# Residual cross-attention and MLP in fp32 halves: transfers, conversions and projections re-timed, and the first batch's output projection placed in the last attention group

## The diff under test

Five things are done. The conversions, maxima, projections and per-group steps stand at other tiles of the score loop: all 16 maxima by tile 7 and not 9, the own scores and the turned maxima at tile 8 and not 9, ScalarE's and VectorE's share of them at tile 9 and not 10, q taken out at tile 7 or 8 and not 8, 10 or 11. The loads of the next batch's inputs are issued in groups 0 and 1, all of them ahead of the maxima, and none stands between stacks any more. The wide pieces start at tile 4 of the last batch's group 2, not 8. The attended values of batch 0 come back in group 2, and its output projection is computed in group 3 behind tiles 8, 10, 12 and 14, into the four banks `ps_proj` and `ps_max`; the residual x is turned in that group as well, into four buffers. The values' bias bv is added when the attended values are split, for every batch, and the 64 one-column matmuls are gone.

```diff
@@ -239,22 +237,25 @@
-            ends = (2, 3, 5, 7, 8, 10, 12, 14, 14, TILES)
+            ends = (2, 4, 6, 8, 10, 12, 14, TILES)
...
-        turn_at = {(1, 6): (0,), (1, 7): (1,), (1, 11): (2,), (1, 12): (3,), (1, 14): (4,), (1, 15): (5,),
-                   (2, 2): (6,), (2, 3): (7,)}
-        in_hi_at = {(1, 10): (0,), (1, 11): (1,), (1, 12): (2,), (1, 13): (3,), (2, 0): (4,), (2, 2): (5,), (2, 4): (6,), (2, 5): (7,)}
-        in_lo_at = {(1, 10): (0,), (1, 11): (1,), (1, 12): (2,), (1, 13): (3,), (2, 0): (4,), (2, 2): (5,), (2, 4): (6,), (2, 5): (7,)}
+        turn_at = {(1, 3): (0,), (1, 4): (1,), (1, 7): (2,), (1, 8): (3,), (1, 11): (4,), (1, 12): (5,),
+                   (2, 1): (6,), (2, 2): (7,)}
+        in_hi_at = {(1, 5): (0,), (1, 6): (1,), (1, 8): (2,), (1, 9): (3,), (1, 15): (4,), (2, 0): (5,), (2, 2): (6,), (2, 3): (7,)}
+        in_lo_at = in_hi_at
...
         WIDE = C + C * HID // S
-        wide_at = {(2, i): (i - 8,) for i in range(8, TILES)}
-        wide_at.update({(3, i): (i + TILES - 8,) for i in range(WIDE - TILES + 8)})
-        attended_at = {(3, i): (i - 12,) for i in range(12, 12 + C)}
+        WIDE_FROM = 4
+        wide_at = {(2, i): (i - WIDE_FROM,) for i in range(WIDE_FROM, TILES)}
+        wide_at.update({(3, i): (i + TILES - WIDE_FROM,) for i in range(WIDE - TILES + WIDE_FROM)})
+        attended_at = {(3, 2 * c + 1): (c,) for c in range(C)}
+        turn_x_at = {(3, 4): 0, (3, 7): 1, (3, 10): 2, (3, 13): 3}
+        out_project_at = {(3, 8): 0, (3, 10): 1, (3, 12): 2, (3, 14): 3}
@@ -273,11 +274,11 @@
-            even = (0, 2, 3, 4, 6, 7, 8, 10, 11, 12, 14, 15)
-            slots = (range(4, TILES), even, (0, 2, 3, 7, 8, 10, 11, 12, 13, 14, 15, 15), even)[g]
+            slots = ((4, 5, 5, 6, 7, 7, 9, 10, 11, 12, 13, 14), (0, 2, 3, 4, 5, 6, 9, 10, 11, 12, 13, 14),
+                     (0, 2, 3, 5, 6, 7, 9, 10, 11, 12, 13, 15), (0, 2, 3, 4, 5, 6, 9, 10, 11, 12, 13, 15))[g]
...
-        k_at, q_at = (7, 4, 4, 4), (10, 8, 11, 8)
+        k_at, q_at = (6, 4, 4, 4), (8, 7, 8, 7)
@@ -296,6 +297,9 @@
         m_s = ps_max[0][:, P:2 * P]
+        first_x = (turned[:, 0], turned[:, 1], q_f[:, :], qk_f[:, :])
+        first_y = (y_f[:, :], x_t[:, :])
+        first_o = ps_proj + ps_max
@@ -402,38 +406,42 @@
                     more = not (last and g >= 2)
-                    if g == 1 and not last:
-                        for j in range(C):
+                    if g < 2 and not last:
+                        for j in range(C * g, C * (g + 1)):
...
                     if last and g == 2:
-                        for n in range(6):
+                        for n in range(10):
...
                         for j in range(HG):
-                            if g == 1 and j % 2 == 0 and not last:
-                                load(b + 1, C + j)
-                                load(b + 1, C + j + 1)
...
                     if last and g == 2:
-                        for n in range(6, 10):
+                        for n in range(10, 14):
...
+
+                        for j in range(HG):
+                            sp.wait_ge(stacked[1][j], stack_count(b, 3))
+                        for r in range(2):
+                            sp.wait_ge(attn_stored[r], 2 * DMA)
+                        attended(0, 0)
+                        attended(0, 1)
+                        residual(0, 0)
...
-                        for j in range(HG):
-                            sp.wait_ge(stacked[1][j], stack_count(b, g))
-                        for r in range(2):
-                            sp.wait_ge(attn_stored[r], 2 * DMA)
-                        residual(0, 0)
-                        attended(0, 0)
-                        attended(0, 1)
-                        for n in range(10, WIDE):
+                        for n in range(14, 17):
...
                         attended(0, 2)
+                        residual(0, 1)
+                        wide(17)
+                        wide(18)
                         attended(0, 3)
+                        wide(19)
+                        residual(0, 2)
+                        residual(0, 3)
@@ -471,10 +479,7 @@
             expert_bias(0)
-            residual(0, 1)
             store(B - 1, C - 1)
-            residual(0, 2)
-            residual(0, 3)
@@ -560,14 +565,14 @@
                             own_value(b, g)
-                        n = (i + 6) % TILES
-                        if i >= 10:
+                        n = (i + 7) % TILES
+                        if i >= 9:
...
             batches(pool, batch)
-            for n in range(6, SUMS):
+            for n in range(7, SUMS):
@@ -650,7 +655,7 @@
                 wait(act, o_mm, C * b)
-                act.copy(a_hi[:, c], a_raw[:, c % 2]).then_inc(a_hi_made, 1)
+                act.activation(a_hi[:, c], a_raw[:, c % 2], ACT.Identity, bias=bv_col[:, c:c + 1]).then_inc(a_hi_made, 1)
@@ -681,7 +686,7 @@
                     for i in range(TILES):
-                        if i == 10 and maximum:
+                        if i == 9 and maximum:
@@ -702,6 +707,8 @@
                             for c in attended_at.get((g, i), ()):
+                                if c == 0:
+                                    act.wait_ge(small_landed, 4 * DMA)
@@ -709,8 +716,8 @@
                 if n == 0:
-                    act.wait_ge(wide_lo_made, WIDE)
-                    act.wait_ge(den_mm, HG * C * B)
+                    act.wait_ge(y_f_made, C)
+                    act.wait_ge(attn_made, C * B)
@@ -718,10 +725,10 @@
-            def y_high(b, c):
+            def y_high(b, c, y=y_f):
...
                 wait(act, h_mm, KH * b)
-                act.copy(y_hi[:, c], y_f[:, :]).then_inc(y_hi_made, 1)
+                act.copy(y_hi[:, c], y[:, :]).then_inc(y_hi_made, 1)
@@ -740,13 +747,10 @@
-            act.wait_ge(small_landed, 4 * DMA)
+            for c in range(C):
+                y_high(0, c, first_y[c % 2])
             w2_high(0)
-            y_high(0, 0)
-            y_high(0, 1)
             w2_high(1)
-            y_high(0, 2)
-            y_high(0, 3)
@@ -879,13 +883,21 @@
                 dve.wait_ge(a_hi_made, C * b + c + 1)
-                dve.tensor_tensor(a_lo[:, c], a_raw[:, c % 2], f(a_hi[:, c]), ALU.subtract).then_inc(a_lo_made, 1)
+                dve.scalar_tensor_tensor(out=a_lo[:, c], in0=a_raw[:, c % 2], scalar=bv_col[:, c:c + 1], in1=f(a_hi[:, c]),
+                                         op0=ALU.add, op1=ALU.subtract).then_inc(a_lo_made, 1)
...
+
+            def turn_first_x(c):
+
+                dve.wait_ge(x_landed, (P // QUAD) * DMA * (c + 1))
+                if c == 0:
+                    dve.wait_ge(in_lo_made, 2 * C * B)
+                dve.transpose(first_x[c], x_raw[:, :]).then_inc(x_made, 1)
@@ -947,18 +959,17 @@
                             numerator(*after(b, g, -1))
-                        if i == 11 and started:
+                        if i == 10 and started:
...
                             k_low(*nxt2)
-                        if i == 10 and bound:
-                            own_max(*nxt)
...
                             q_low(*nxt2)
-                        if i == 10 and bound:
+                        if i == 9 and bound:
+                            own_max(*nxt)
@@ -972,7 +983,11 @@
                             for c in attended_at.get((g, i), ()):
+                                if c == 0:
+                                    dve.wait_ge(small_landed, 4 * DMA)
                                 attended_low(0, c)
+                            if (g, i) in turn_x_at:
+                                turn_first_x(turn_x_at[g, i])
@@ -980,8 +995,6 @@
                 dve.wait_ge(w2_hi_made, n + 1)
-                if n == 0:
-                    dve.wait_ge(attn_made, C * B)
@@ -994,12 +1007,23 @@
                 wait(dve, y_lo_made, n)
-                dve.scalar_tensor_tensor(out=y_f[:, :], in0=ps_proj[c % 2][:, :], scalar=bias_o[:, c:c + 1],
+                dve.scalar_tensor_tensor(out=y_f[:, :], in0=ps_proj[c % 2][:, :], scalar=bo_col[:, c:c + 1],
...
-            def y_low(b, c):
+            def first_y_out(c):
+
+                dve.wait_ge(o_mm, c + 1)
+                dve.wait_ge(x_made, c + 1)
+                if c == 0:
+                    dve.wait_ge(av_mm, TILES * (C * B - 1) + 2 * HG)
+                    dve.wait_ge(sum_made, sums_of(C * B - 1, 1, HG - 1))
+                wait(dve, y_lo_made, c - 1)
+                dve.scalar_tensor_tensor(out=first_y[c % 2], in0=first_o[c][:, :], scalar=bo_col[:, c:c + 1],
+                                         in1=first_x[c], op0=ALU.add, op1=ALU.add).then_inc(y_f_made, 1)
+
+            def y_low(b, c, y=y_f):
                 dve.wait_ge(y_hi_made, C * b + c + 1)
-                dve.tensor_tensor(y_lo[:, c], y_f[:, :], f(y_hi[:, c]), ALU.subtract).then_inc(y_lo_made, 1)
+                dve.tensor_tensor(y_lo[:, c], y[:, :], f(y_hi[:, c]), ALU.subtract).then_inc(y_lo_made, 1)
```

(77 more changed lines are left out.)

## The program it belongs to

```python
# x, f: (8, 512, 512); 16 heads of 32; HID 2048
query = f + b_self
key   = concatenate([x + b_prev, f + b_self], 1)
q, k, v = query @ Wq + bq, key @ Wk + bk, concatenate([x, f], 1) @ Wv + bv
# each query sees the keys of x up to its batch's length, and its own key of f
weights = softmax([mask(q @ k_x.T), (q * k_f).sum(-1)] * 32 ** -0.5)
attn = weights[..., :-1] @ v_x + weights[..., -1:] * v_f
x = x + attn @ Wo + bo
h = gelu(x @ W1 + b1)
x = x + concatenate([h @ W2 + b2, h @ We[expert] + be[expert]], -1)
```

## Baseline

| | before |
|---|---|
| median of 3 runs | 1941.41 us (1937.86 to 1957.42) |
| the profiled execution: time, span | 1959.29 us, 1957.5 us |
| TensorE matmul busy | 1794.4 us (92%) |
| TensorE weight loads busy | 1305.5 us (67%) |
| VectorE busy | 937.5 us (48%) |
| ScalarE busy | 711.9 us (36%) |
| GpSimd busy | 628.1 us (32%) |
| granted TensorE clock, mean | 0.948 |

### Profiler output for the unedited kernel

One profiled execution on the slowest core, in us unless ns is written; L12 is line 12 of the kernel. 1 busy time (PEld: TensorE's weight loads), 2 busy tenths in 40 slices (PEclk: granted clock), 3 DMA queues, 4 the chain that ended last, 5 costly groups with the idle time before them and its releaser, 6 DMA issues.

```text
span 1957.5 us, 27844 instructions
## 1 busy us (share of the span) xinstructions
PE 1794.4 (92%) x8384; PEld 1305.5 (67%) x8384; DVE 937.5 (48%) x1399; ACT 711.9 (36%) x1258; POOL 628.1 (32%) x489
## 2 busy tenths in 40 slices
PE   6989989989799899898899599999999999999997
PEld 5655646656556556465564178888888888888886
DVE  4566466665766666657657652323232323232311
ACT  3344344443443444434334423332323232323222
POOL 3256456383655663836545610000000000000000
PEclk8999889989999899899898689999999999999999
DMA  6262343342523533425314332212121221212111
GB/s 141 41 127 68 75 82 90 66 104 52 114 63 73 105 84 72 92 64 101 76 46 117 119 92 65 41 47 38 48 36 45 36 49 32 54 27 59 22 26 22
DMA packets 361052, 132.67 MB, mean 68 GB/s; under 512 B 288202, under 2 KB 328138, under 8 KB 360978
## 3 DMA queue, kind: packets, MB, share of 16 engines
q1 hardware_dynamic: 356370, 129.75, 30.6%
q10 hardware_dynamic: 4608, 2.10, 0.4%
HBM read 62.02 MB, written 18.89 MB: 41 GB/s over the span
## 4 chain that ended last, share of the span: by engine, by line
PE 67%; issue 10%; SPq 6%; DMA 5%; DVE 5%; POOL 4%; ACT 1%; POOLq 0%; DVEq 0%; ACTq 0%
PE ps_proj L1121 8%; PE ps_av L1073 6%; PE ps_av L1074 6%; PE ps_av L1075 6%; PE ps_max L1152 5%; PE ps_av L1192 4%; PE ps_proj L1073 3%; DMA stacks<-parts 3%; PE ps_proj L1074 3%; PE ps_proj L1075 3%; PE ps_max L1074 3%; PE ps_score L1074 3%; PE ps_max L1073 3%; PE ps_score L1073 3%; PE ps_max L1075 3%
## 5 line engine op out<-in xcount | busy, mean ns | idle before, releaser
L642 ACT ACTIVATE p_f<-ps_score 128x512 f32<-128x512 f32 x512 | 304.9, 599 | 500.5 <-PE ps_score L1179 430.3
L835 DVE TENSOR_REDUCE m_col<-ps_max 128x1 f32<-128x512 f32 x512 | 331.6, 683 | 274.3 <-PE ps_max L1152 272.4
L537 POOL TENSOR_TENSOR p_sum<-p_sum,p_f 128x512 f32<-128x512 f32 x256 | 339.8, 1358 | 3.5 <-ACT p_f L642 3.5
L1006 DVE TENSOR_TENSOR h_lo<-h_f,h_hi 128x512 fp32r<-128x512 f32 x128 | 88.3, 690 | 479.8 <-ACT h_hi L732 479.7
L1152 PE MATMUL ps_max<-stacks 97*128 97x512 f32 x512 | 200.1, 445 | 99.0 <-DMA stacks<-parts 68.7
L534 POOL TENSOR_TENSOR p_sum<-p_f 128x512 f32<-128x512 f32 x128 | 166.9, 1328 | 253.9 <-PE ps_av L1201 251.7
L1179 PE MATMUL ps_score<-stacks 99*128 99x512 f32 x512 | 217.3, 431 | 27.4 <-ACT p_f L642 27.4
L1121 PE MATMUL ps_proj<-in_hi,w_hi 128*128 128x512 f32 x512 | 213.7, 417 | 11.2 <-POOL in_lo L542 7.6
L1152 PEld LDWEIGHTS ps_max<-stacks 97*128 97x128 f32 x512 | 99.3, 199 | 172.0 <-DVE m_col L835 76.8
L1121 PE MATMUL ps_proj<-in_lo,w_hi 128*128 128x512 f32 x512 | 209.7, 410 | 0.0
L1121 PE MATMUL ps_proj<-in_hi,w_lo 128*128 128x512 f32 x512 | 208.8, 408 | 0.0
(11 more groups left out here) (116 smaller groups left out, 2720.6 us busy)
## 6 DMA issues: line engine op xcount, KB each, us to landing
stacks<-parts SPq DMA_DIRECT2D x384, 128.0 KB
raw<-in_x_dram SPq DMA_DIRECT2D x128, 64.0 KB, 2.3
raw<-in_fside_BxSxS_dram SPq DMA_DIRECT2D x128, 64.0 KB, 2.2
den<-own_scratch SPq DMA_DIRECT2D x128, 64.0 KB, 2.8
attn_scratch<-num SPq DMA_DIRECT2D x32, 256.0 KB, 3.0
x_raw<-in_x_dram SPq DMA_DIRECT2D x128, 64.0 KB, 2.2
a_raw<-attn_scratch SPq DMA_DIRECT2D x32, 256.0 KB, 3.4
we_raw<-in_L_cond_We_dram SPq DMA_DIRECT2D x32, 256.0 KB, 2.8
```

Source lines behind the costliest of these rows:

```text
L537: pool.tensor_tensor(p_sum[:, j], p_sum[:, j], now, ALU.add).then_inc(sum_made, 1)
L642: act.activation(p_f[:, i % FLIGHT], ps_score[i % 2][:, :], ACT.Exp, scale=SCALE).then_inc(p_made, 1)
L835: dve.tensor_reduce(m_col[:, n % C, n // C:n // C + 1], ps_max[n % 2][:, :], AX.X, ALU.max).then_inc(max_made, 1)
L1006: dve.tensor_tensor(h_lo[:, m % 2], h_f[:, :], f(h_hi[:, m % 2]), ALU.subtract).then_inc(h_lo_made, 1)
```

## Measured

Run time went down by 5.0%.

| | before | after |
|---|---|---|
| median of the executions | 1949.41 us (1937.86 to 1966.88, 4) | 1850.39 us (1848.33 to 1861.40, 4) |
| ratio after / before | | 0.9496, 95% interval 0.9406 to 0.9586 |
| profiled execution: time, span | 1959.29 us, 1957.5 us | 1852.25 us, 1850.4 us |
| TensorE matmul busy | 1794.4 us | 1741.3 us |
| VectorE / ScalarE / GpSimd busy | 937.5 / 711.9 / 628.1 us | 911.5 / 712.2 / 623.7 us |

Medians are over all executions; the ratios leave out executions over 1.5% above the fastest of their kernel, which were two of ten with only the loads moved (1974.28 and 1979.31 us) and one of ten with only the transition changed (3870.65 us).

A forecast was written before the change was run, and what follows sets the result against it. TensorE was taken to bound both places, with its idle time and work leaving its queue to be won. 1941 - 25 (loop) - 27 (transition) = 1889 us, taken as 1888, 8 times in 10 between 1850 and 1925.

The forecast's parts named there:

- About 1.2 us off each of 30 stack waits, 35 us: Score loop: stacks issued behind maxima's transfers, now one tile earlier, shorten TensorE's 2.3 us waits by about 1.2 us each, 35 us.
- Packed maxima give back 10 us: Score loop: VectorE's maxima packed into eight tiles, in group 1 beside two transposes, cost 10 us in waits for maxima.
- Net 25 us: Score loop: 35 us off stack waits, less 10 us given back in waits for maxima.
- Transition, 27 us: Transition: 9 us of one-column matmuls, 14 us of projection and some 8 us of ScalarE wait gained, 4 us back; net 27.
- The 9 us of one-column matmuls: Transition: the matmuls between the denominators' end and the first output projection go, 9 us.
- The four blocks of the output projection: Transition: the projection's 48 matmuls move into the last group, where TensorE stood idle; at most 21 us, 14 taken.
- the stop behind ScalarE: Last group: wide pieces begun four tiles earlier shorten TensorE's 9.59 us wait behind ScalarE by some 8 us.
- The way to no gain: Score loop: SyncE's queue and packed tiles lose some 30 us; kernel ends at 1945 us; within 1% 0.13, slower 0.05.
- the packed tiles: Score loop, part of the no-gain case: VectorE's packed tiles make TensorE wait for maxima twice as long in every group.

## Review

### Why the direction was right and the size too small

**The main cause of the 99 us.** Before, the next batch's inputs were loaded, transposed and split so late that the end of group 1 and the start of group 2 stalled in every batch: from group 1's own scores to group 2's TensorE took 35 to 37 us on average (in two traces of the old loop) for 132 matmuls, and in one such interval of 36.2 us the granted clock was 0.86. With the loads, transposes and splits of the change, and everything else as before, the same 132 matmuls took 29.1 us and the kernel 1896.1 instead of 1943.5 us. With the projection thirds closed up as well it took 1886.9, a ratio of 0.9719: 55 us, more than half of the gain. Both halves are needed. Moving the loads without the transposes left the time where it was (0.9973, interval 0.9936 to 1.0010): the 4.3 us wait for stacks went, a wait of 1.8 us for late splits came in its place, the clock stayed low, and the interval shrank by about 1 us. The transposes cannot come earlier without the loads that they read, and with half of the loads issued behind the stacks VectorE waited 56.6 us for its inputs and the kernel took 59 us more.

The rest of the gain: the steps of a group moved one tile earlier, alone, took 31 us off (ratio 0.9838), and the new transition, alone, 9 us (0.9953). These sum to the whole within its error. In the loop, though, two of them get in each other's way: the interval from group 1 to 2 took 27.8 us with the input path alone and 30.5 us in the whole change, with the same matmuls (141 in each of two that were set side by side), about 19 us over seven batches. A wait for GpSimd's splits (1.5 us) and a lower clock are there; why is open.

**"About 1.2 us off each of 30 stack waits, 35 us."** Right in size for the waits, and partly by luck: they fell by 41 us, from 68.7 to 28.1, but not evenly. The seven waits at the start of group 2 fell by 2.5 us each, 18 us together, and those fell just as far with the input path changed alone, with no maximum earlier. The earlier cadence alone brought all waits to 41.8 and gave 31 us of time.

**"Packed maxima give back 10 us."** Wrong in sign: TensorE's waits for maxima fell from 28.3 us (24.2 us in the trace with only the transition changed) to 9.2 us. With the input path alone they were 14.5 us in all, with the cadence, which is the packing itself, 19.9 us, and 6.1 of these are one wait behind a long multiply of VectorE (see the last section). That two maxima at every tile, with projection thirds beside most of them, fit VectorE better than the old uneven steps is a likely reason, not a tested one. The prediction had looked only at VectorE's load.

**The step that failed: "Net 25 us" for the loop.** It measured 78 to 92 us. The sum took only waits, evenly over 30 boundaries. The prediction names that no input load delays a stack any more, but the sum gave nothing for the input path, though each batch had one interval in four that was 8 us longer than its neighbour with more matmuls, and nothing for the clock: the same 4520 matmuls were busy 906.2 us before and 873.1 after. A stop of TensorE was charged with its own length only, and the half-speed matmuls that stood behind such stops (0.63 us each where they take 0.39 us at full clock, after a stop of 4.33 us) were left out.

**"Transition, 27 us."** Over-sized: the stretch got 15 us shorter (78.8 to 63.7), and the transition's part of the change alone took 9 us off the kernel. The 9 us of one-column matmuls went. The four blocks of the output projection did not fill the long stops, which both stand ahead of them, but they cost next to nothing where they stand: the last seven scores, their values and denominators and the 48 matmuls of the blocks took 16.8 us without a gap, where before six scores, values and denominators alone took 19.2 us, with waits between them and a low clock. What failed is the stop behind ScalarE: it was to shrink by 8 us and turned from one of 9.59 us into two, 6.85 and 8.49 us. The second was an order in SyncE's queue: a residual load that waits for a transpose stood ahead of the last pieces of W1. With it behind them the stretch was 54.8 us, 24 us less than before, which is near the 27. So the gain was there in the stretch, and about 9 us of it were lost in the queue; that the whole kernel gets faster by them is not shown (1848.73 against 1850.39 us).

**The way to no gain.** A queue held back by pieces and loads was the named risk for the loop. It came true in the transition only, for one load. Nor did the packed tiles make TensorE wait longer for maxima.

The time of 1850.39 us lies at the very edge of the predicted range of 1850 to 1925: faster by 99 us where 53 were forecast. Two errors, the loop 50 to 70 us too small and the transition 12 us too large, partly hid each other. That the time falls inside the range, by 0.4 us, is luck rather than foresight: before took 1941.41 us in the executions that the prediction started from and 1949.41 us beside after, and the ratio of 0.9496 applied to 1941.41 us would give 1844 us.

### What to carry to other kernels

Look for the interval of a periodic loop that is longer than its neighbours for the same instructions, before summing waits over all of them; its excess is shared by waits that hide one another, and taking away only the one that the profile names can win next to nothing, as moving the loads did. Check the parts of a change against the whole interval by interval, as two that help alone can collide in one place. A stop of TensorE is priced with the low clock that may follow it: compare busy time per matmul before and after. In an in-order queue that issues transfers, a transfer that waits for a fresh buffer should stand behind all that are ready, and one that is moved back must still land before an in-order engine reaches it.

### What the runs showed of the hardware that was not expected

VectorE's multiply of two 128x512 fp32 tiles in SBUF, which normalizes the attended values, takes 0.69 to 1.76 us in the trace of after (median 1.53). In some batches of other traces it took 7 or 9 us. These are all its executions in before, in the kernel with only the loads moved, and in after (duration in ns min/median/max):

```profile
L901 DVE TENSOR_TENSOR num<-num,den x32: 691/1482/7111, 130.8 to 1145.8; 128x512 f32<-128x512 f32 x32
```

```profile
L901 DVE TENSOR_TENSOR num<-num,den x32: 691/1490/7114, 128.2 to 1147.9; 128x512 f32<-128x512 f32 x32
```

```profile
L913 DVE TENSOR_TENSOR num<-num,den x32: 691/1526/1753, 123.8 to 1050.8; 128x512 f32<-128x512 f32 x32
```

One of them in before, with GpSimd beside it (VectorE, then GpSimd):

```profile
924.50 7.11 DVE L901 TENSOR_TENSOR num<-num,den 128x512 f32<-128x512 f32 x1
```

```profile
923.64 1.29 POOL L534 TENSOR_TENSOR p_sum<-p_f 128x512 f32<-128x512 f32 x1
924.87 2.53 POOL L537 TENSOR_TENSOR p_sum<-p_sum,p_f 128x512 f32<-128x512 f32 x2
927.31 1.31 POOL L542 TENSOR_TENSOR in_lo<-turned,in_hi 128x512 fp32r<-128x512 f32 x1
928.55 2.52 POOL L537 TENSOR_TENSOR p_sum<-p_sum,p_f 128x512 f32<-128x512 f32 x2
```

GpSimd ran without a gap from before the multiply began to 931.07, and the multiply ended at 931.61. All eight long ones of the nine traces ended so, 0.54 to 0.56 us after a gapless run of GpSimd did. The Trainium skill, "SBUF — State Buffer" (SBUF: two separate sides), says that a VectorE instruction with two SBUF inputs and a GpSimd instruction that reads SBUF share a port pair that is an exclusive lock, held for the whole instruction, so that the other "fully blocks". The trace agrees with that as far as a multiply that ends with its neighbour's run can show it. But a long multiply outlasts several instructions of GpSimd, and a busy GpSimd alone does not bring it about: of the other 30 multiplies of before 29 also began inside such a gapless run and took 0.90 to 1.76 us. At one and the same place, between group 1's own scores and group 2's and 9.5 us into a run of 16 us, five batches of before show 0.90 to 0.98 us and two 7.11 us. What decides is open.

Each long multiply holds up the maxima behind it: the four intervals of the loads-only kernel that have one took 40.5 to 41.9 us, the three without 33.9 to 35.8. There were two in the profiled before, which so lies above the median, four with only the loads moved, one each with only the cadence changed and with the later residual load, and none in the other five traces. The wide spread of before's executions (1937.86 to 1966.88 us) may come from it; no run shows that. Six of the eight stand at the place just named, which in after lies about 6 us into GpSimd's run in six of seven batches; whether the change makes the event rarer was not tested. It is not the main cause of the gain: the old loop without any long multiply took 1000.9 us, and the new one 922.4 us.
